# Gated experts of the last stage as three rounded products each

### Which function is being tuned?

```python
def _L1_ffn_ref(inputs, gate_w, gate_b, expert_w, expert_b):
    THRESHOLD = 0.1
    x = inputs.reshape(-1, 256)
    gate_logits = jax.nn.softmax(x @ gate_w + gate_b, axis=-1)
    selected = (gate_logits >= THRESHOLD).astype(x.dtype)
    weights = gate_logits * selected
    wsum = jnp.sum(weights, axis=-1, keepdims=True)
    weights = weights / jnp.where(wsum == 0, jnp.ones_like(wsum), wsum)
    out = jnp.zeros((x.shape[0], 256), dtype=x.dtype)
    for e in range(8):
        out = out + weights[:, e:e + 1] * (x @ expert_w[e] + expert_b[e])
    return out.reshape(*inputs.shape[:-1], 256)

x = _layernorm(x + _L1_attn_ref(x, ...))                       # m_ in the kernel
x = _layernorm(x + _L1_xattn_ref(x, ctx_1024, ctx_1024, ...))  # x_ in the kernel
x = _layernorm(x + _L1_ffn_ref(x, ...))                        # g_ in the kernel
```

### Which lines change?

The experts' weights and the turned input of the experts are each kept as two parts: the value rounded to float32r (hi) and the remainder (lo). A unit's contraction half, one float32 matmul before, becomes three float32r matmuls into the same accumulator: hi by hi, hi by lo, lo by hi. The weights are parted once, at the start of the stage, by ScalarE (hi) and VectorE (lo); the input once per batch, by halves. For the logits the two parts of the gate weights stand side by side (16 columns), and the parts of the result are added on VectorE. To make room, `x_in` and `fb` have one buffer and not two, `acc` and `x5` lie over the weights once these are parted, and some other tiles lie over spent ones. In the step, TensorE's scores now follow unit 11 and do not precede it, and on VectorE the remainders and the additions of unit 11 precede `m_faded`.

```diff
-        x_in, fb = ([r.sb(f"{n}{u}", [P, T, D]) for u in range(2)] for n in ("x", "fb"))
+        x_in, fb = r.sb("x", [P, T, D]), r.sb("fb", [P, T, D])
...
-        x5 = [r.sb(f"x5{u}", [P, T, D]) for u in range(2)]
-        x5T = [r.sb(f"x5T{u}", [P, DH, S]) for u in range(2)]
+        raw = ew[:, :, :, :].rearrange("p h e d -> p (h e d)")
+        x5, acc = ([raw[:, (2 * i + u) * T * D:(2 * i + u + 1) * T * D].rearrange("p (t d) -> p t d", d=D) for u in range(2)] for i in range(2))
+        ew_hi, ew_lo = (r.sb(f"ew_{n}", [P, DH, E, D], F32R) for n in ("hi", "lo"))
+        gw_parts = r.sb("gw_parts", [P, DH, 2 * E], F32R)
+        x5_hi, x5_lo = ([r.sb(f"x5_{n}{u}", [P, DH, S], F32R) for u in range(2)] for n in ("hi", "lo"))
...
             def load(b):
-                u = b % 2
-                sp.dma_start(x_in[u][:, :, :], tok(a["x2"][b])).then_inc(ld[u], 16)
-                sp.dma_start(fb[u][:, :, :], tok(a["fallback"][b])).then_inc(ld[u], 16)
+                wait(sp, m_f, 5 * (b - 2) + 2)
+                sp.dma_start(x_in[:, :, :], tok(a["x2"][b])).then_inc(ld, 16)
+                sp.dma_start(fb[:, :, :], tok(a["fallback"][b])).then_inc(ld, 16)
...
-            sp.wait_ge(m_z, 1)
-            load(3)
             for s_ in range(1, B + 3):
-                if has(s_ + 3):
-                    sp.wait_ge(m_z, s_ + 1)
-                    load(s_ + 3)
+                if has(s_ + 2):
+                    load(s_ + 2)
...
             def x_finish(b):
                 act.wait_ge(x_root, b + 1)
+                if b == 0:
+                    act.wait_ge(w_lo_up, 4)
...
             def g_turned(c):
...
-                act.activation(x5T[c % 2][:, :, :], ps_w[:, :, :], ACT.Copy).then_inc(g_xT, 1)
+                for h in range(DH):
+                    act.activation(x5_hi[c % 2][:, h, :], ps_w[:, h, :], ACT.Copy).then_inc(g_xT, 1)
+
+            def weights_hi(h):
+                if h == 0:
+                    act.activation(gw_parts[:, :, 0:E], gw[:, :, :], ACT.Copy)
+                for e in range(0, E, 4):
+                    act.activation(ew_hi[:, h, e:e + 4, :], ew[:, h, e:e + 4, :], ACT.Copy).then_inc(w_hi_up, 1)
...
             def first():
+                weights_hi(0)
                 x_values(0, 0)
                 x_turned(0)
                 m_scale(1)
+                weights_hi(1)
                 x_keys(0)
...
+            def weights_lo():
+                dve.wait_ge(k.result_st[0], 16 * E)
+                for h in range(DH):
+                    for e in range(0, E, 4):
+                        dve.wait_ge(w_hi_up, 2 * h + e // 4 + 1)
+                        if h == e == 0:
+                            dve.tensor_tensor(gw_parts[:, :, E:], gw[:, :, :], gw_parts[:, :, 0:E].bitcast(F32), ALU.subtract)
+                        dve.tensor_tensor(ew_lo[:, h, e:e + 4, :], ew[:, h, e:e + 4, :], ew_hi[:, h, e:e + 4, :].bitcast(F32),
+                                          ALU.subtract).then_inc(w_lo_up, 1)
+
+            def g_remainders(c):
+                wait(dve, g_e, U * (c - 1))
+                for h in range(DH):
+                    dve.wait_ge(g_xT, DH * c + h + 1)
+                    dve.tensor_tensor(x5_lo[c % 2][:, h, :], ps_w[:, h, :], x5_hi[c % 2][:, h, :].bitcast(F32), ALU.subtract).then_inc(g_rest, 1)
...
-                    then(dve.tensor_tensor(lg[:, :, :], ps_l, row(gb[:, :]).to_broadcast([P, T, E]), ALU.add))
+                    then(dve.tensor_tensor(lg[:, :, :], ps_l[:, :, 0:E], row(gb[:, :]).to_broadcast([P, T, E]), ALU.add))
+                    then(dve.tensor_tensor(lg[:, :, :], ps_l[:, :, E:], lg[:, :, :], ALU.add))
...
             def first():
+                weights_lo()
                 x_maxima(0, 0)
                 m_front(1, 1)
...
                 g_add(d, 10)
                 if has(s_):
                     m_gated(s_)
+                if has(c):
+                    g_remainders(c)
+                g_add(d, 11)
+                if has(s_):
                     m_faded(s_)
-                g_add(d, 11)
...
+            def products(c):
+
+                hi, lo = x5_hi[c % 2], x5_lo[c % 2]
+                return (hi, ew_hi), (hi, ew_lo), (lo, ew_hi)
...
             def g_logits(c):
-                pe.wait_ge(g_xT, c + 1)
+                pe.wait_ge(g_xT, DH * (c + 1))
+                if c == 0:
+                    pe.wait_ge(w_lo_up, 4)
+                pe.wait_ge(g_rest, DH * (c + 1))
                 for t in range(T):
                     for h in range(DH):
-                        ins = pe.matmul(ps_l[:, t, :], x5T[c % 2][:, h, t * P:(t + 1) * P], gw[:, h, :], start=(h == 0), stop=(h == DH - 1))
+                        pe.matmul(ps_l[:, t, :], x5_hi[c % 2][:, h, t * P:(t + 1) * P], gw_parts[:, h, :], start=(h == 0), stop=False)
+                    for h in range(DH):
+                        ins = pe.matmul(ps_l[:, t, 0:E], x5_lo[c % 2][:, h, t * P:(t + 1) * P], gw_parts[:, h, 0:E], start=False, stop=(h == DH - 1))
                 ins.then_inc(g_lg, 1)
...
                 wait(pe, g_acc, 2 * n - 2)
                 for h in range(DH):
-                    ins = pe.matmul(ps_e[n % 2][:, :, :].rearrange("p e d -> p (e d)"), x5T[c % 2][:, h, t * P:(t + 1) * P],
-                                    ew[:, h, e:e + 2, :].rearrange("p e d -> p (e d)"), start=(h == 0), stop=(h == DH - 1))
+                    for i, (x, w) in enumerate(products(c)):
+                        ins = pe.matmul(ps_e[n % 2][:, :, :].rearrange("p e d -> p (e d)"), x[:, h, t * P:(t + 1) * P],
+                                        w[:, h, e:e + 2, :].rearrange("p e d -> p (e d)"), start=(h == i == 0), stop=(h == DH - 1 and i == 2))
                 ins.then_inc(g_e, 1)
...
                 unit(d, 10)
                 if has(c):
                     g_turn(c)
+                unit(d, 11)
                 if has(s_):
                     m_scores(s_)
-                unit(d, 11)
```

More of the change, by code:

```diff
@@ L603, in __init__ @@
         self.wq, self.wk = (self.cT0[:, h, :].rearrange("p (a b) -> p a b", b=D) for h in range(2))
-        self.wv, self.woT = (sb([P, DH, D]) for _ in range(2))
+        spent = sb([P, 2 * DH, D])
+        self.wv, self.woT, self.side = spent[:, 0:DH, :], spent[:, DH:, :], spent[:, 0:T, :]
         self.wqk, self.wvo = sb([P, DH, D]), sb([P, DH, D])
         self.bq, self.bk, self.bv = (sb([P, DH]) for _ in range(3))
-        self.bqw, self.bkw, self.bvw = (sb([P, DH, P]) for _ in range(3))
+        wide = sb([P, 3 * DH, P])
+        self.bqw, self.bkw, self.bvw = (wide[:, i * DH:(i + 1) * DH, :] for i in range(3))
+        self.aT = wide[:, 0:T, :]
         self.g_bias, self.cq_w, self.cq_b = sb([P, DH]), sb([P, D]), sb([P, 1])
@@ L2011, in stage_tail @@
     U = 2 * E
-    NF, NB, NG = 6, 3, 9
+    NF, NB, NG = 6, 3, 10
     with ExitStack() as ctx:
@@ L2029, in stage_tail @@
         g, g2 = r.sb("g", [P, T]), r.sb("g2", [P, T])
-        aT = r.sb("aT", [P, T, P])
+        aT = k.aT
         x4 = [k.x4, r.sb("x41", [P, T, D])]
@@ L2035, in stage_tail @@
         mask = [r.sb(f"mask{u}", [P, T, S], U8) for u in range(2)]
-        x5 = [r.sb(f"x5{u}", [P, T, D]) for u in range(2)]
-        x5T = [r.sb(f"x5T{u}", [P, DH, S]) for u in range(2)]
+        raw = ew[:, :, :, :].rearrange("p h e d -> p (h e d)")
[3 more added lines that the diff above has]
+        x5_hi, x5_lo = ([r.sb(f"x5_{n}{u}", [P, DH, S], F32R) for u in range(2)] for n in ("hi", "lo"))
         zx = r.sb("zx", [P, T, D])
         x4T, gT, v = r.sb("x4T", [P, DH, S]), r.sb("gT", [P, DH, S]), r.sb("v", [P, T, D])
-        side, cq, cq_sum = r.sb("side", [P, T, D]), r.sb("cq", [P, T]), r.sb("cq_sum", [P, T])
+        side, cq, cq_sum = k.side, r.sb("cq", [P, T]), r.sb("cq_sum", [P, T])
         s = [r.sb(f"s{j}", [P, S]) for j in range(2)]
@@ L2050, in stage_tail @@
         gateT = r.sb("gateT", [E, T, P])
-        acc = [r.sb(f"acc{u}", [P, T, D]) for u in range(2)]
         st6m, mvm, vem, rm = r.sb("st6m", [P, T, 6]), r.sb("mvm", [P, T, 2]), r.sb("vem", [P, T]), r.sb("rm", [P, T])
@@ L2061, in stage_tail @@
         ps_y = ps_w[:, :, :].rearrange("p h (t d) -> p (h t) d", d=D)
-        ps_l = ps_w[:, 0, 0:T * E].rearrange("p (t e) -> p t e", t=T)
+        ps_l = ps_w[:, 0, 0:T * 2 * E].rearrange("p (t e) -> p t e", t=T)
         ps_gT = ps_w[0:E, 0, :].rearrange("e (t q) -> e t q", t=T)
@@ L2077, in stage_tail @@
         past_dve, past_pool, past_sp = (r.sem(n) for n in ("past_dve", "past_pool", "past_sp"))
-        ld, gat, cld, st = ([r.sem(f"{n}{u}") for u in range(2)] for n in ("ld", "gat", "cld", "st"))
+        gat, cld, st = ([r.sem(f"{n}{u}") for u in range(2)] for n in ("gat", "cld", "st"))
+        ld = r.sem("ld")
         m_f, m_z, m_var, m_root, m_x3, m_x3b = (r.sem(n) for n in ("m_f", "m_z", "m_var", "m_root", "m_x3", "m_x3b"))
@@ L2087, in stage_tail @@
```

(19 more changed lines are left out.)

### Where does the old version spend its time?

One profiled execution on the slowest core, in us unless ns is written; L12 is line 12 of the kernel. 1 busy time (PEld: TensorE's weight loads), 2 busy tenths in 40 slices (PEclk: granted clock), 3 DMA queues, 4 the chain that ended last, 5 costly groups with the idle time before them and its releaser, 6 DMA issues. The chain is left out here.

```text
span 1866.2 us, 26861 instructions
## 1 busy us (share of the span) xinstructions
PE 1718.7 (92%) x8629; PEld 1094.8 (59%) x8629; DVE 1288.1 (69%) x2898; ACT 1057.7 (57%) x2720; POOL 652.9 (35%) x866
## 2 busy tenths in 40 slices
PE   7999978899898989899878999999779999999997
PEld 5565644455554555555457888887556566566553
DVE  2686589899999999999524444543557787875555
ACT  4335689999999999999323323232444343334320
POOL 2000055566667667666420001001633232402100
PEclk9999989999999999999999999999889999999999
DMA  6247851212222232221683445431421110200000
GB/s 226 76 163 278 278 130 42 68 57 62 87 69 83 69 95 68 75 81 45 220 268 119 147 136 169 136 124 47 137 65 57 51 49 26 51 29 1 12 12 22
DMA packets 164076, 183.34 MB, mean 98 GB/s; under 512 B 19652, under 2 KB 143803, under 8 KB 162912
## 3 DMA queue, kind: packets, MB, share of 16 engines
q1 hardware_dynamic: 157792, 165.46, 28.1%
q0 software_dynamic: 6144, 16.18, 2.8%
HBM read 119.01 MB, written 63.18 MB: 98 GB/s over the span
## 5 line engine op out<-in xcount | busy, mean ns | idle before, releaser
L940 POOL TENSOR_SCALAR xa_probs<-xa_probs,xa_small 128x512 f32<-128x512 f32 x512 | 345.6, 691 | 212.6 <-DVE xa_small L1104 212.6
L1013 ACT ACTIVATE xa_probs<-xa_ps_s,xa_small 128x512 f32<-128x512 f32 x512 | 363.1, 751 | 16.8 <-DVE xa_small L1110 15.6
L1110 DVE TENSOR_REDUCE xa_small<-xa_ps_s 128x2 f32<-128x1024 f32 x256 | 309.0, 1208 | 20.2 <-PE xa_ps_s L1390 19.7
L1403 PE MATMUL xa_ps_t<-xa_ident,xa_probs 128*128 128x128 f32 x2048 | 301.7, 281 | 12.6 <-DVE brief L770 5.1
L1403 PEld LDWEIGHTS xa_ps_t<-xa_ident,xa_probs 128*128 128x128 f32 x2048 | 227.0, 141 | 142.3 <-ACT brief L772 30.0
L2817 PE MATMUL ta_ps_e<-late,ta_x5T 128*128 128x512 f32 x512 | 235.8, 595 | 1.2 <-DVE ta_acc L2544 1.2
L1390 PE MATMUL xa_ps_s<-xa_k,xa_q 96*128 96x512 bf16 x496 | 149.5, 383 | 44.3 <-ACT xa_probs L1013 43.9
L2544 DVE SCALAR_TENSOR_TENSOR ta_acc<-ta_ps_e,ta_gate,ta_acc 128x256 f32<-128x256 f32 x256 | 123.1, 481 | 87.3 <-PE ta_ps_e L2817 81.0
L2817 PEld LDWEIGHTS ta_ps_e<-late,ta_x5T 128*128 128x128 f32 x512 | 94.3, 190 | 96.2 <-issue 85.4
L772 ACT ACTIVATE late<-xa_ps_t 128x512 f32<-128x512 f32 x228 | 142.1, 661 | 5.1 <-PE xa_ps_t L1403 4.9
L1712 ACT ACTIVATE ex_hid<-ex_ps_g 128x512 f32<-128x512 f32 x64 | 38.3, 598 | 183.2 <-PE ex_ps_u L1942 183.2
(11 more groups left out here) (437 smaller groups left out, 3365.4 us busy)
## 6 DMA issues: line engine op xcount, KB each, us to landing
scratch_qk_parts<-front_w_all SPq DMA_DIRECT2D x16, 768.0 KB, 5.8
xa_q<-scratch_qk_parts SPq DMA_DIRECT2D x186, 64.0 KB
xa_k<-scratch_qk_parts SPq DMA_DIRECT2D x186, 64.0 KB
scratch_buf<-late SPq DMA_DIRECT2D x8, 1024.0 KB, 5.3
early<-in_L_ffn_Wg SPq DMA_DIRECT2D x16, 512.0 KB, 4.0
early<-in_L_ffn_Wu SPq DMA_DIRECT2D x16, 512.0 KB, 4.8
early<-in_L_ffn_Wd SPq DMA_DIRECT2D x16, 512.0 KB, 5.6
ex_xs<-scratch_buf SPq DMA_DIRECT2D x16, 512.0 KB, 5.3
```

Source lines behind the costliest of these rows:

```text
L940: ins = pool.tensor_scalar(probs[n % NP][:, t, :], probs[n % NP][:, t, :], rinv[n % 2][:, t:t + 1], 1.0, ALU.mult, ALU.mult)
L1013: ins = act.activation(probs[n % NP][:, t, :], ps_s[j][:, t % 2, :], ACT.Exp, bias=nmax[n % 2][:, t:t + 1], accum_out=rsum[n % 2][:, t:t + 1])
L1110: dve.tensor_reduce(nmax[n % 2][:, 2 * j:2 * j + 2], ps_s[j][:, :, :], AX.X, ALU.max, negate=True).then_inc(max_up, 1)
L1403: ins = pe.transpose(ps_t[t % 2][:, i * P:(i + 1) * P], probs[m % NP][:, i, t * P:(t + 1) * P], ident[:, :])
```

### How long did it take before?

| | before |
|---|---|
| median of 3 executions | 1872.29 us (1870.23 to 1879.68) |
| profiled execution, its own time | 1868.04 us |
| its span in the profile | 1866.2 us |
| TensorE (PE) busy | 1718.7 us, 92% |
| TensorE weight loads (PEld) | 1094.8 us, 59% |
| VectorE (DVE) busy | 1288.1 us, 69% |
| ScalarE (ACT) busy | 1057.7 us, 57% |
| GpSimd (POOL) busy | 652.9 us, 35% |
| unit matmuls (L2817) in the chain that ended last | 10% of the span |

### What was predicted before the run?

TensorE was taken to set the last stage's pace, until VectorE's additions hold it; 43.5 us saved in units, less 6, 2 and 2 us, gave 33.5 us less: 1839 us, between 1824 and 1857.

### Faster or slower?

Faster: a run takes 1.6% less time than it did.

| | before | after |
|---|---|---|
| median | 1871.76 us (1870.23 to 1879.68, 4 executions) | 1842.16 us (1840.85 to 1845.72, 4 executions) |
| ratio after to before | | 0.9836, 95% interval 0.9805 to 0.9868 |
| profiled execution, its own time | 1868.04 us | 1841.45 us |
| its span | 1866.2 us | 1839.7 us |
| TensorE busy | 1718.7 us, 92% | 1689.4 us, 92% |

The kernel became faster by 29.6 us; the interval of the ratio means 25 to 36 us. (The median of before comes from four executions here, and from three ahead of the prediction.)

What follows compares the result with a forecast made beforehand.

Steps and rivals of the forecast that it cites:

- main term: Last stage, expert units on TensorE: six rounded products (1.38 us) replace four float32 passes (1.72 us), 43.5 us less over 128 units.
- The step that failed: Last stage: units that find an accumulator late because of VectorE's added remainders, 1 us per step, 6 us off the gain.
- The side costs: Two amounts taken off the gain: 2 us for roundings and subtractions at the start, 2 us for the single input buffer.
- The 2 us there for parting the weights: Start of last stage: half of ScalarE's four roundings stand ahead of the keys on the path, 2 us off the gain.
- The 2 us for the single input buffer: The second batch's load starts late with one input buffer, which may hold ScalarE for some 2 us.
- The sum: Whole kernel: 43.5 - 6 - 2 - 2 = 33.5 us less, so about 1839 us.
- The other side: Last stage: VectorE cannot go below 55 us a step, start pays 9 us, load 5 us: 1886 us; slower 0.03.

### Why was the prediction right, and where it was not?

The prediction was 1839 us; the time is 1842.16 us, faster by 29.6 us. Its main term held, one of the terms taken off the gain named the wrong cause, and that the sum came so close is in part luck.

The output is stored once a batch, eight times in all. The steps from the first store to the fifth are called the middle steps here; what lies ahead of them and behind them are the two ends of the last stage.

- **The cause of the gain is TensorE's pace in the expert units, and it was sized rightly.** The prediction put four float32 instructions, 0.43 us apart, against six rounded products, 0.23 us apart: 43.5 us in 128 units. In the last stretch of the stage, where units stand alone, a unit took 1.725 us before and 1.39 us after: 42.9 us. With the units alone put back to float32 and everything else of the change kept, the kernel took 1882.37 us against 1846.18 us for the change on the same chip: 36.2 us came back, more than the net gain. The middle steps of that kernel took 65.2 us, as before the change. That TensorE set the pace, so that its time could be taken off the step, also held: in 55 us of the middle it is busy for 54.99 us after the change.
- **The count of passes alone would give more than was gained.** The Trainium skill's page FP8 and Floating Point Precision, section TensorE Precision Notes, says that true float32 takes four passes through the array, the high and low parts each with each; the change writes three of these four out by hand. By that count a unit would fall to three quarters, from 1.725 us to an estimated 1.29 us; the trace has 1.39 us, a ratio of 0.81. A rounded product starts 0.23 us behind the last one, while half a unit in float32, two instructions 0.43 us apart, takes 0.86 us, a quarter of which is 0.215 us.
- **The step that failed: 6 us taken off for VectorE's additions that come late.** The waits of TensorE and its weight loads for these additions went from 1.2 and 8.7 us to 3.4 and 8.6 us; that is 2 us, not 6. What took most of the missing time in the middle was TensorE's clock. In three of four middle steps it fell to the lower of its two levels for some 3 us behind a row of small matmuls (scores, logits, outer products), and these steps took 61.9 us and not 60.3: 4.8 us in all. Before the change no middle step had such a fall. VectorE's added work has its part in this, but not by late additions: with the remainders of the input neither computed nor waited for, the kernel took 1837.42 us, 8.8 us less than the change on the same chip. In the traces of these two kernels the last stage differs by 7.2 us: 4.9 us are the three falls that are gone, 2.0 us lie behind the fifth store, and 0.4 us, 0.1 us a step, are the middle steps beside their falls.
- **What brings the falls is shown in part.** In the change TensorE waits for these remainders ahead of the logits, for 0.12 us in a middle step. With the remainders neither computed nor waited for, no middle step had a fall; with them computed and waited for, but their values not used, two of four steps had one again. With the outer products moved into the wait, the middle had none, but two came in the last steps, and the time stayed (1845.48 us). Putting the scores ahead of the unit between them and the logits again left a wait of 0.05 us and falls in two of four steps (1845.71 us). With float32 units the middle had none, but there TensorE did not wait either: the logits started 0.81 us behind the first of the scores, as without the remainders, and not 0.94 us as in the change. So the shorter units uncover a wait that the longer ones had covered, and in no run did the middle steps have falls without it. Whether shorter units do anything more toward a fall is not shown; the kernel with float32 units had one too, in its last steps, behind a wait of 0.45 us ahead of the logits. Why one step falls and the next, with the same instructions, does not, stays open. The Trainium skill's page TensorE: Matmul & The Clock Gate, Part 1, says that the array has two clocks and that its recent activity decides which one is granted; the two levels are what these traces have, and no run here shows how the activity is counted.
- **The side costs: 4 us were taken off, and some 4 to 7 us were measured.** With float32 units and all of the side changes the kernel was slower than before by a factor of 1.0037 (1.0017 to 1.0058), about 7 us, and its last stage by 6.2 us: 3.0 us up to the first store of the output and 3.2 us behind the fifth. About 1.6 us of the latter is the fall just named, which the change itself does not have. The prediction looked for these costs at the start only. The 2 us there for parting the weights stand against 1.5 us in one trace of the change, where the first reading of the attention is copied out that much later, counted from the stage's first matmul, and against nothing in another. The 2 us for the single input buffer were not needed: the second load is there before ScalarE asks for it, which goes on without idle time:

```profile
1333.51 0.60 ACT L2341 ACTIVATE ta_exT<-ta_ps_v 128x512 f32<-128x512 f32 x1 [0.74 <-PE ta_ps_v L2805]
1334.10 1.70 ACT L2231 ACTIVATE ta_z<-ta_x,route_s 128x256 f32<-128x256 f32 x4
```

  The part at the end was left out of the sum. There the logits' wait for the remainders is longer than in the middle, about 0.75 us in each of the last two steps that have logits; leaving the remainders out shortened the stretch behind the fifth store by 2.0 us.
- **The sum.** Of the 42.9 us the last stage shows 28.2 us in the traces of before and after. Of the 14.7 us that are missing, 4.8 us are the falls of the clock and about 4.6 us the side costs at the ends without the fall that only the float32 units had; some 5 us are left, which no run here assigns. The prediction had 10 us missing. It came within 3.2 us of the time because its main term was right and, by luck, the wrongly named one had nearly the right size.
- **The other side**, VectorE holding the step at 55 us so that nothing is gained, did not come: VectorE still waited 0.4 us for TensorE in each unit of the last stretch. The 55 us were also not a step but the length of the stretch that was read: from store to store a step was 65.2 us long before the change, with 50.2 us of VectorE's work, and after it 60.3 us where the clock held, with 51.5 us. The sum did not use the 55 us.

### What carries over to other kernels?

Where TensorE is full and a float32 product is large, price the rounded products by their starts in a stage that already has them, not by the busy times of overlapping matmuls; this gave what the units save within 1 us. Then look at both ends of the stage, where what the change adds is no longer covered by other work. And in a step that is all TensorE, read the starts of the small matmuls and the granted clock behind them after the change: shorter large matmuls can uncover a wait, and here a wait of a tenth of a microsecond, too short to show as idle time, came with steps that were 1.6 us longer.

### What was not expected of the hardware?

The clock fell in a stretch in which TensorE shows as busy without a gap (4.00 of 4.00 us, granted clock 0.64 and 0.82). It did so in three of four like steps, and in the same three in two traces of the change, on the same instructions, though these stood some 6 us later in the second. With the remainders left out, and the wait for them, there was no fall from the first store to the end of the work. With other work put into the wait, the middle steps had none, and two appeared in the last steps, at 1748 and 1796 us.
